# Causal mask of the exponentials: bf16 products on TensorE in place of selects on GpSimd

## The diff under test

A second triangle, `causal_t`, is built once on Pool. In each slot, after the products of the exponentials' scores and before the mask of the maxima, PE adds for each of the two banks one bf16 product of the identity with that triangle onto the diagonal blocks (256 or 512 columns). The exponential then waits for that product, and `attend` waits for the exponential. The 384 selects are gone.

```diff
+    causal_t = sb("causal_t", [P, P], BF16)
...
+            nc.gpsimd.affine_select(out=causal_t[:], in_=causal_t[:], compare_op=ALU.is_ge, fill=NEG,
+                                    base=0, pattern=[[1, P]], channel_multiplier=-1).then_inc(setup_pool, 1)
...
-            def mask(n, s):
-
-                pool.wait_ge(exp_done, SLOTS * n + s + 1)
-                pr = probs[s // 6][:, s % 6]
-                if s % 6 in (2, 3):
-                    v = pr.rearrange("p b (a q) -> p (b a) q", q=P)
-                else:
-                    v = pr.rearrange("p b (m q) -> p (b m) q", q=T)[:, :, 0:P]
-                nc.gpsimd.affine_select(out=v, in_=v, compare_op=ALU.is_ge, fill=0.0, base=0,
-                                        pattern=[[0, v.shape[1]], [1, P]], channel_multiplier=-1
-                                        ).then_inc(masked, 1)
...
-                    if live(i - 1):
-                        mask(i - 1, s)
...
-                        last = mm(exp_pair[:, b, a * w:(a + 1) * w], k[r, g, at:at + P],
-                                  q[r, g, at:(m + 1) * T], start=(a == 0), stop=(a == (3 if both else 1)),
-                                  skip_group_check=True)
-                        if a == (3 if both else 1):
-                            last.then_inc(exp_ready, 1)
+                        mm(exp_pair[:, b, a * w:(a + 1) * w], k[r, g, at:at + P], q[r, g, at:(m + 1) * T],
+                           start=(a == 0), stop=False, skip_group_check=True)
+                if live(n - 1):
+                    for b in range(2):
+                        dst = exp_pair[:, b].rearrange("p (a q) -> p a q", q=P if j in (2, 3) else T)[:, :, 0:P]
+                        mm(dst, ident_bf[:], causal_t[:].unsqueeze(1).broadcast_to([P, dst.shape[1], P]),
+                           start=False, stop=True, skip_group_check=True).then_inc(exp_ready, 1)
...
-                pe.wait_ge(masked, SLOTS * n + 6 * o + (6 if gl else 4))
+                pe.wait_ge(exp_done, SLOTS * n + 6 * o + (6 if gl else 4))
```

More of the change, by code:

```diff
@@ L318, in attention @@
     exp_done = sem("exp_done")
-    masked = sem("masked")
     y_ready = sem("y_ready")
@@ L462, in _ @@
             nc.gpsimd.memset(causal[:], 0.0).then_inc(setup_pool, 1)
+            nc.gpsimd.memset(causal_t[:], 0.0).then_inc(setup_pool, 1)
             nc.gpsimd.memset(neg_half[:], -0.5).then_inc(setup_pool, 1)
-            pool.wait_ge(setup_pool, 3)
+            pool.wait_ge(setup_pool, 4)
             nc.gpsimd.affine_select(out=ident[:], in_=ident[:], compare_op=ALU.not_equal, fill=1.0,
@@ L468, in _ @@
                                     base=0, pattern=[[-1, P]], channel_multiplier=1).then_inc(setup_pool, 1)
-            pool.wait_ge(setup_pool, 5)
+            nc.gpsimd.affine_select(out=causal_t[:], in_=causal_t[:], compare_op=ALU.is_ge, fill=NEG,
+                                    base=0, pattern=[[1, P]], channel_multiplier=-1).then_inc(setup_pool, 1)
+            pool.wait_ge(setup_pool, 7)
             nc.gpsimd.tensor_copy(ident_bf[:], ident[:]).then_inc(consts_ready, 1)
```

## The computation

```python
att1 = jnp.einsum('bhqd,bhkd->bhqk', q1, k1) * scale
att2 = jnp.einsum('bhqd,bhkd->bhqk', q2, k2) * scale
att1 = jax.nn.softmax(jnp.where(causal, att1, neg), axis=-1)
att2 = jax.nn.softmax(jnp.where(causal, att2, neg), axis=-1)
att = att1 - lam * att2
y = jnp.einsum('bhqk,bhkd->bhqd', att, v)
...                                   # norm per head, c_w, residual, layer norm
# then top 2 of 8 experts and a shared expert, residual, layer norm
```

## Baseline

| | us |
|---|---|
| median of 3 runs | 1568.87 (1568.21 to 1578.71) |
| profiled execution: time | 1568.21 |
| profiled execution: span of the trace | 1566.4 |
| PE busy | 1298.4 (83% of the span) |
| DVE busy | 1150.5 (73%) |
| ACT busy | 932.6 (60%) |
| POOL busy | 864.4 (55%) |
| mean granted clock of TensorE | 0.893 of full speed |

### One profiled run, no edit

How to read it: one execution, slowest core, us unless ns; L and a number is a source line. 1 busy time by engine, 2 the same in 40 slices (tenths; PEclk the granted TensorE clock), 3 DMA queues, 4 the chain that set the end, 5 groups by cost and what they waited for, 6 DMA issues and landing times. The chain is left out here.

```text
span 1566.4 us, 31807 instructions
## 1 busy us (share of the span) xinstructions
PE 1298.4 (83%) x10601; PEld 860.6 (55%) x10601; DVE 1150.5 (73%) x2816; ACT 932.6 (60%) x1388; POOL 864.4 (55%) x1288
## 2 busy tenths in 40 slices
PE   2488898898899889889888989884599999997765
PEld 2344555555555555455545555452477777775543
DVE  3367889888878888987888788762667666665655
ACT  1045666566556566566656556551388888886565
POOL 2024655577566567676656657666405555565544
PEclk9998999899889889988989789776799999999777
DMA  3545564655555555545645445101446666663441
GB/s 61 71 60 76 95 82 104 82 97 100 94 79 93 92 89 100 92 71 106 96 95 85 94 69 76 32 15 43 156 164 214 232 237 221 220 237 101 135 126 36
DMA packets 114154, 169.44 MB, mean 108 GB/s; under 512 B 16101, under 2 KB 64151, under 8 KB 108874
## 3 DMA queue, kind: packets, MB, share of 16 engines
q1 hardware_dynamic: 103626, 149.43, 44.0%
q0 software_dynamic: 9088, 16.94, 3.9%
q10 hardware_dynamic: 1280, 1.05, 0.4%
HBM read 78.83 MB, written 38.97 MB: 75 GB/s over the span
## 5 line engine op out<-in xcount | busy, mean ns | idle before, releaser
L718 DVE TENSOR_REDUCE maxima<-pair 128x2 f32<-128x512 f32 (+1 forms) x768 | 491.9, 681 | 147.9 <-PE pair L936 142.2
L600 ACT ACTIVATE probs<-pair 128x1024 f32<-128x1024 f32 x384 | 393.1, 1024 | 178.2 <-PE pair L925 174.7
L488 POOL TENSOR_SCALAR_AFFINE_SELECT probs<-probs 128x512 f32<-128x512 f32 (+1 forms) x384 | 301.6, 791 | 355.0 <-ACT probs L600 349.8
L917 PE MATMUL pair<-k_stack,q_stack 24*128 24x256 f32 (+1 forms) x2048 | 237.8, 331 | 104.8 <-DVE maxima L718 65.3
L917 PEld LDWEIGHTS pair<-k_stack,q_stack 24*128 24x128 f32 x2048 | 162.9, 204 | 225.7 <-DVE maxima L718 159.0
L1506 DVE TENSOR_TENSOR h_lo<-h,h_hi 128x512 fp32r<-128x512 f32 x220 | 158.5, 722 | 121.5 <-ACT h_hi L1388 121.4
L925 PE MATMUL pair<-q_stack,k_stack 25*128 25x128 f32 (+1 forms) x2048 | 239.3, 335 | 2.3 <-ACT probs L600 2.3
L1325 POOL DMA_INDIRECT y_dram<-y_row,xin x156 | 153.4, 983 | 153.4 <-DVE y_row L1471 114.1
L973 PE MATMUL pair<-probs,v_aug 128*32 128x512 f32 (+1 forms) x2048 | 223.8, 561 | 0.0
L936 PE MATMUL pair<-causal,ident_bf 128*128 128x256 bf16 (+1 forms) x768 | 196.2, 341 | 0.0
L925 PEld LDWEIGHTS pair<-q_stack,k_stack 25*128 25x128 f32 x2048 | 164.2, 209 | 6.1 <-issue 3.1
(11 more groups left out here) (197 smaller groups left out, 2518.6 us busy)
## 6 DMA issues: line engine op xcount, KB each, us to landing
w_block<-w_dram SPq DMA_DIRECT2D x39, 1024.0 KB, 5.0
q_stack<-part_hi SPq DMA_DIRECT2D x256, 64.0 KB
k_stack<-part_hi SPq DMA_DIRECT2D x256, 64.0 KB
xin<-xs_dram SPq DMA_DIRECT2D x39, 260.0 KB, 4.7
q_stack<-part_lo SPq DMA_DIRECT2D x128, 64.0 KB
k_stack<-part_lo SPq DMA_DIRECT2D x128, 64.0 KB
w_block<-y_dram SPq DMA_DIRECT2D x16, 512.0 KB, 4.2
w_dram<-fw_hi SPq DMA_DIRECT2D x9, 512.0 KB, 3.2
```

Of the source, the lines that this page charges most:

```text
L488: nc.gpsimd.affine_select(out=v, in_=v, compare_op=ALU.is_ge, fill=0.0, base=0, pattern=[[0, v.shape[1]], [1, P]], channel_multiplier=-1). ...
L600: nc.scalar.activation(probs[s // 6][:, s % 6].rearrange("p b q -> p (b q)"), exp_pair[:].rearrange("p b q -> p (b q)"), ACT.Exp, scale=SC ...
L718: nc.vector.reduce_max(dst, src, AX.X).then_inc(max_done, 1)
L917: mm(max_bank[(c + b) % 3][:, a * w:(a + 1) * w], q[r, g, at:at + P], k[r, g, m * T:m * T + w], start=(a == 0), stop=False, skip_group_che ...
```

## Expected

The prediction took a tight loop of PE and DVE to bound attention, about 1,000 of 1,566 us. It summed 1,569 + 113 for products - 60 (45 stalls, 15 idle time) = 1,622, predicting 1,620 us, range 1,575 to 1,665.

## On the chip

New time over old: 1.0044, so close to no change.

| | before | after |
|---|---|---|
| median of 20 runs, us | 1574.15 | 1581.56 |
| profiled execution, time / span, us | 1568.21 / 1566.4 | 1575.17 / 1573.4 |
| PE busy | 1298.4 (83%) | 1341.8 (85%) |
| DVE busy | 1150.5 (73%) | 1117.7 (71%) |
| POOL busy | 864.4 (55%) | 567.5 (36%) |

The ratio of after to before is 1.0044 (95% interval 1.0024 to 1.0063): 7 us longer. Two of the changed kernel's 20 runs, of 1597.0 and 2449.2 us, were slow and are left out of the ratio. Most of the difference arises in attention: in the profiled executions, 7.0 us apart, the experts' stage takes 460.8 us before and 462.3 us after (span less the start of its first product), which leaves 5.5 us. The granted clock differs in every execution, and not only in the profiled ones: its mean is 0.861 to 0.899 in those of the kernel before, and 0.914 to 0.951 in those of the changed one that the ratio rests on.

The account below looks back on a forecast made before the run.

Parts of the forecast that it names:

- The sign: Whole kernel: the change makes it slower; slower by over 1% was given a chance of 0.83.
- PE and DVE pace attention, and Pool does not: Attention, about 1,000 of 1,566 us: PE and DVE in a tight loop; Pool, busy 130.5 of 200 us, does not bound.
- The products cost 113 us: Attention slots: eight pairs of 256 columns (0.22 us each), four of 512 (0.44 us), 3.5 us per sequence, 113 over 32.
- nearly all of this reaches the end: Attention: added products stand ahead of the maxima's mask, so of their 113 us only 15 us fall in PE's waits for DVE.
- 45 us back from DVE's stalls behind Pool: Attention: without Pool's selects, DVE's small product stalls less and PE's idle time behind the maxima shrinks, 45 us back together.
- 15 us of products that fill idle time: Attention: 15 us of the added products fall where PE would have waited for DVE.
- the 47 us that the prediction counted mostly on: DVE's small product at L733, 533 against 166 ns: most of 128 x 0.37 = 47 us should go without the selects.
- That one DVE instruction stands for the stalls: Attention: the stall gain was figured on DVE's small SBUF product at L733, 533 ns against 166 ns at L730.
- The products cost because they put off DVE's maxima: Attention slots: products ahead of the maxima's mask put off the DVE chain too, so they don't merely fill idle time.
- The strongest way to the other side: Attention: ending DVE's stalls frees 60 us, PE's 122 us idle swallows most products, near 1,545 us; faster by over 1%: 0.07.

## Afterwards

### Why the prediction came out wrong

The measured outcome is a change of 0.4% (7 us longer), where 1,620 us, some 50 us longer, was forecast. The sign came out as forecast, the size did not; the median of 1,582 us lies at the lower edge of the stated range of 1,575 to 1,665 us. The main cause: TensorE's granted clock was at its lower level (1.2 GHz, "half clock") for 198 of 900 us of attention before and for 44 us after, and PE's busy time shrinks by about 0.34 us for each microsecond less of it. It is the products that brought this: added alone they took the 198 us down to 92, while taking the selects alone away left 167. The added products cost PE some 93 us of work; about 54 us came back through the clock and 37 us as less idle time of PE. These three are estimates from the traces; they sum to 2 us, and 7 us was measured.

Step by step:

- PE and DVE pace attention, and Pool does not: held. With selects and products both left out the kernel still took 1539 us (2.2% shorter), so Pool's 302 us of selects were worth 35 us.
- The products cost 113 us, 0.22 us for a pair of 256 columns: nearly held as work of PE. With the half clock's share taken off, PE's busy time is 92 to 100 us longer over the 32 sequences in all four kernels with 768 such products more, and the products done twice in the changed kernel add 104 us to that.
- That nearly all of this reaches the end (98 us, after 15 us that fall in idle time): **this is the step that failed.** It put the clock's term at nothing. With the products added and the selects kept, the kernel was 54 us longer and not about 98 us. Its granted clock from 300 to 900 us was 0.92 to 0.96 in windows of 200 us, against 0.87 to 0.89 before, and its half-clock time fell from 198 to 92 us, worth about 31 us; PE's idle time gave back some 7 us. In the changed kernel the clock's term is about 54 us. The prediction took the clock of before as given, though the profile of before showed it at 0.89 while PE was busy for 175.5 of 200 us.
- 45 us back from DVE's stalls behind Pool, and 15 us of products that fill idle time: the sum of 60 us was too small, as the clock was left out, and its parts were somewhat too large. PE's idle time in one of the 32 sequences fell from 3.7 to 2.6 us, 37 us in all. DVE's product with the negated lambda fell from 533 to 288 ns, 31 us over its 128, and not by the 47 us that the prediction counted mostly on. Taking the selects away was worth 35 us by the kernel with neither selects nor products, of which some 13 us are the clock's, and 47 us between the kernel with products and selects (1.0343) and the changed one (1.0044).
- That one DVE instruction stands for the stalls: too narrow. With just the stalled DVE product fed from PSUM, it fell from 533 to 166 ns and the kernel gained only 9 us, as part of the wait moved to another DVE instruction on SBUF (487 to 840 ns).
- The products cost because they put off DVE's maxima: not the whole of it. Moved behind the maxima's mask they cost 27 us more, since PE then waited 62.6 us for the exponentials and not 27.1 us (in 800 us) and was idle for 3.6 us of a sequence and not 2.6 us. But with the selects kept and the maxima's mask products doubled, in place of new ones at the exponentials, 768 such products cost only 27 us against 54 us. PE's work grew about as much (93 and 100 us), and more came back through the clock (46 against 31 us) and as less idle time (12 against 7 us).
- The strongest way to the other side (PE's idle share swallows the products, near 1,545 us) had a part of the truth: 37 of the 122 us of idle time went. The clock, which this rival left out too, gave back more.

How sure is the clock? What the runs show is that half-clock time fell with every addition of PE work, at two places and with Pool busy or silent: 198 to 92 and 198 to 75 us with the selects, 167 to 44 to 10 us without them; and that Pool's silence alone hardly moved it, 198 to 167 us. In the trace of before a DVE stall of 2.68 us left PE idle for 2.57 us; about 1.5 us after PE's return it ran at 1.2 GHz for about 10 us, almost fully busy. The Trainium skill says of the clock, in "TensorE: Matmul & The Clock Gate", Part 1, "What's actually happening": "the default state is throttled, and activity releases the throttle". The traces agree: PE worked more and the lower level took less time, and it came behind an idle gap.

Not shown: a run with the same products and a clock held high. Nor do the runs show by what the products keep the clock up. It is not by closing PE's gaps alone: with the products added beside the selects PE's idle time in a sequence stayed near 3.7 us (3.5), and with the maxima's products doubled there were 26 gaps of 1.5 us or more in place of 17, with less than half of the time at half clock. The 0.34 us is a fit over 30 sequences with a standard error of 0.07, which makes the 54 us uncertain by some 11 us, and each kernel's split comes from one trace.

The stall of that DVE product fits what the Trainium skill says in "SBUF — State Buffer", section "Who interferes with whom": a DVE instruction with two SBUF inputs contends with a GpSimd instruction that reads SBUF, and one with at most one such input, outside the two-port modes, does not. The traces agree: with both inputs in SBUF it took 533 ns beside Pool's selects, with one moved to PSUM 166 ns.

### What to carry to other kernels

Before work is added to or taken from TensorE, look at its granted clock in the stage: where it is below full though PE is nearly always busy, added products may return part of their price by keeping the clock up (about a third to three fifths of it here), and removed ones may give less than their time; the latter no run here shows. Price the removal of an off-path engine's work by the waits that it causes, all of its victims together, not by its own busy time. And when several buffers close loops around one engine, ask for each loop what a later product does to it: at the exponentials such products cost the kernel twice what they cost at the maxima, though PE's work grew about as much.

### What was not expected of the hardware

- Adding 768 bf16 products to a TensorE that was busy 88% of the time raised its granted clock from 0.89 to 0.94 (500 to 700 us) with everything else kept, and doubling the change's own products took it from 0.97 to 1.00.
- A PE gap of 2.57 us, with a partly idle stretch behind it (1.27 of 2 us busy), was followed by about 10 us at half clock, and half clock came behind shorter gaps too: the kernel before has 25 such stretches and 17 gaps of 1.5 us or more.
- At half clock a score product of 256 columns took 494 ns where it took 324 ns at full clock, and PE's busy time grew by about 0.34 us, not 0.5 us, for each microsecond at half clock (an estimate by the line over 30 sequences).
- A wait of DVE behind Pool is passed on when its victim is taken out: 533 to 166 ns in one instruction, 487 to 840 ns in another.
